# The order of a pair of blocks in an edge network with segment sums

## What was changed

The hidden output's full copy has four buffers of its own, where there were two for four chunks, and the sums have two banks and two buffers. On TensorE two blocks make one loop step: `M1(b)`, `M2(b-1)`, `M1(b+1)`, `AGG(b-2)`, `AGG(b-1)`, `M2(b)`, with the reads of the window table in front of `M1(b+1)` and the further windows of both blocks in one branch after the first set of `M2(b)`. On ScalarE the next block's `E_HI` stands in front of `HIDDEN`, on VectorE its `E_LO` in front of `HID_LO`. VectorE's transpose of the edges comes inside the message, between its additions and its splits, and both sums of a pair are added one after the other. The parts of the diff left out fit the callers outside the loop to this.

```diff
--- before.py
+++ after.py
@@ -110,7 +110,6 @@
         eT = sb("eT", [P, KF, EB])
         eT_hi = [sb(f"eT_hi{i}", [P, KF, EB], F32R) for i in range(2)]
         eT_lo = [sb(f"eT_lo{i}", [P, KF, EB], F32R) for i in range(2)]
-        hid = sb("hid", [P, 2, EB])
         hid_hi = [sb(f"hid_hi{i}", [P, KH, EB], F32R) for i in range(2)]
         hid_lo = [sb(f"hid_lo{i}", [P, KH, EB], F32R) for i in range(2)]
         hg = [sb(f"hg{i}", [P, J, F]) for i in range(2)]
@@ -125,10 +124,14 @@
         part_id = sb("part_id", [P, 1])
         part_i = sb("part_i", [P, 1], I32)
         part_q = sb("part_q", [P, 1])
-        summed = sb("summed", [P, FQ])
+        summed = [sb(f"summed{i}", [P, FQ]) for i in range(2)]
         ident = sb("ident", [P, P])
         dst_i = sb("dst_i", [P, 2, EB], I32)
         dst_f = sb("dst_f", [P, 2, EB])
+        hid_01 = sb("hid_01", [P, 2, EB])
+        hid_23 = dst_i[:, :, :].bitcast(F32)
+        hid = [hid_01[:, 0, :], hid_01[:, 1, :], hid_23[:, 0, :], hid_23[:, 1, :]]
         src_i, src_f = (
             h_sb[:, 4 * n:4 * n + 4, :].rearrange("p t f -> p (t f)").rearrange("p (c e) -> p c e", c=2)
@@ -163,8 +166,7 @@
         psH = [bank(f"psH{i}", [P, EB]) for i in range(3)] + psT[0:1]
         psM = [bank(f"psM{q}", [P, 2, F]) for q in range(2)]
-        psA = bank("psA", [P, PIECES, FQ])
-        H_BANK = [0, 1, 2, 3]
+        psA = [psT[1][:, 0:PIECES * FQ].rearrange("p (c f) -> p c f", c=PIECES), bank("psA", [P, PIECES, FQ])]
         src_banks = [psM[q][:, :, :].rearrange("p a b -> p (a b)") for q in range(2)]
         dst_banks = [psT[k][:, :] for k in range(KF)]
...
@@ -434,7 +436,7 @@
                                                 start=False, stop=(k == KF - 1))
                     last.then_inc(m1_done, 1)
-            def M2(b, par, kind, first=False, sets=J):
+            def M2(b, par, kind, first=False, sets=J, after_one=None):
                 hi, lo = w2[kind]
                 pe.wait_ge(hlo_done, 4 * b + 4)
                 for j in range(sets):
@@ -448,6 +450,8 @@
                         last = nc.tensor.matmul(ps, hid_lo[par][:, k, c], hi[:, k, :],
                                                 start=False, stop=(k == KH - 1))
                     last.then_inc(m2_done, 1 if j + 1 < sets else 1 + J - sets)
+                    if j == 0 and after_one is not None:
+                        after_one()
             extra = pe.alloc_register("pe_further_windows")
             pe.reg_mov(extra, 0)
@@ -456,26 +460,32 @@
                 for j in range(sets):
                     for t in range(P // Q):
-                        last = nc.tensor.matmul(psA[t * Q:(t + 1) * Q, :, :], s[:, j, :],
+                        last = nc.tensor.matmul(psA[par][t * Q:(t + 1) * Q, :, :], s[:, j, :],
                                                 msg_top[par][:, j, :, t * FQ:(t + 1) * FQ],
                                                 start=(j == 0), stop=(j == sets - 1), tile_position=(0, t * Q))
                 return last
-            def AGG(b, par, first=False, sets=J):
-                more = pe.value_load(win_row[0:1, bass.ds(4 * b + 1, 1)], min_val=0, max_val=NW - 1)
-                before = pe.snap(extra, min_val=0, max_val=BLOCKS * NW)
+            def further(b):
+                return pe.value_load(win_row[0:1, bass.ds(4 * b + 1, 1)], min_val=0, max_val=NW - 1)
+            def so_far():
+                return pe.snap(extra, min_val=0, max_val=BLOCKS * NW)
+            def AGG(b, par, before=None, sets=J):
                 pe.wait_ge(mlo_done, 2 * b + 2)
                 pe.wait_ge(sel_done, b + 1)
-                if not first:
-                    pe.wait_ge(added, b)
+                if before is not None:
+                    pe.wait_ge(added, b - 1)
                     pe.wait_ge(addedx, before + 1)
                 sum_window(par, sel[par], sets).then_inc(agg_done, 1)
-                return before, more
-            def AGGX(b, par, state, sets=J):
-                before, more = state
+            def AGGX(b, par, more, sets=J):
+                before = so_far()
                 with pe.If(more > 0):
                     with pe.Fori(1, more + 1) as w:
                         pe.wait_ge(added, b + 1)
@@ -496,25 +506,40 @@
             M1(2, 0, "e")
             M2(1, 1, "e")
             pe.wait_ge(wrow_in, 16)
-            state = AGG(0, 0, first=True)
-            AGGX(0, 0, state)
+            more = further(0)
+            AGG(0, 0)
+            AGGX(0, 0, more)
+            any_more = pe.alloc_register("pe_any_further_window")
             with pe.Fori(0, LOOP) as i:
-                for u in range(2):
-                    b = 2 * i + 3 + u
-                    M1(b, 1 - u, "e")
-                    state = AGG(b - 2, 1 - u)
-                    M2(b - 1, u, "e")
-                    AGGX(b - 2, 1 - u, state)
+                b = 2 * i + 3
+                M1(b, 1, "e")
+                M2(b - 1, 0, "e")
+                more_1, more_0, before = further(b - 2), further(b - 1), so_far()
+                pe.reg_add(any_more, more_1, more_0)
+                pair_more = pe.snap(any_more, min_val=0, max_val=2 * NW)
+                M1(b + 1, 0, "e")
+                AGG(b - 2, 1, before)
+                AGG(b - 1, 0, before)
+                def rest():
+                    with pe.If(pair_more > 0):
+                        AGGX(b - 2, 1, more_1)
+                        AGGX(b - 1, 0, more_0)
+                M2(b, 1, "e", after_one=rest)
             b = BLOCKS - 1
+            more, before = further(b - 2), so_far()
             M1(b, 1, "e", sets=JL)
-            state = AGG(b - 2, 1)
+            AGG(b - 2, 1, before)
             M2(b - 1, 0, "e")
-            AGGX(b - 2, 1, state)
+            AGGX(b - 2, 1, more)
             M2(b, 1, "e", sets=JL)
             for par, sets in ((0, J), (1, JL)):
-                state = AGG(b - 1 + par, par, sets=sets)
-                AGGX(b - 1 + par, par, state, sets)
+                more, before = further(b - 1 + par), so_far()
+                AGG(b - 1 + par, par, before, sets)
+                AGGX(b - 1 + par, par, more, sets)
             pe.wait_ge(wlo_done, 3)
             for g in range(GROUPS + 1):
@@ -565,11 +590,11 @@
                 for m in chunks:
                     act.wait_ge(m1_done, 4 * b + m + 1)
                     n = sets * P
-                    nc.scalar.activation(hid_hi[par][:, m, 0:n], psH[H_BANK[m]][:, 0:n], ACT.Relu,
+                    nc.scalar.activation(hid_hi[par][:, m, 0:n], psH[m][:, 0:n], ACT.Relu,
                                          bias=b1[kind][:, m:m + 1])
-                    if first < 2 or m >= 2:
-                        act.wait_ge(hlo_done, 4 * b + m - 1)
-                    nc.scalar.activation(hid[:, m % 2, 0:n], psH[H_BANK[m]][:, 0:n], ACT.Relu,
+                    if first < 2:
+                        act.wait_ge(hlo_done, 4 * b + m - 3)
+                    nc.scalar.activation(hid[m][:, 0:n], psH[m][:, 0:n], ACT.Relu,
                                          bias=b1[kind][:, m:m + 1]).then_inc(hfull_done, 1)
             def MSG_HI(b, par):
...
@@ -640,8 +665,8 @@
             with act.Fori(0, LOOP) as i:
                 for u in range(2):
                     b = 2 * i + 3 + u
+                    E_HI(b + 1, u)
                     HIDDEN(b, 1 - u, "e")
-                    E_HI(b + 1, u)
                     MSG_HI(b - 1, u)
             b = BLOCKS - 2
@@ -722,21 +747,20 @@
                     if m == 0 and not first:
                         dve.wait_ge(m2_done, 4 * b - 4)
                     n = sets * P
-                    nc.vector.tensor_tensor(hid_lo[par][:, m, 0:n], hid[:, m % 2, 0:n],
+                    nc.vector.tensor_tensor(hid_lo[par][:, m, 0:n], hid[m][:, 0:n],
                                             hid_hi[par][:, m, 0:n].bitcast(F32), ALU.subtract).then_inc(hlo_done, 1)
-            def MSG(b, half, par):
+            def PRE(b, half, par):
                 for q in range(2):
                     dve.wait_ge(m2_done, 4 * b + 2 * q + 2)
                     if q == 0:
                         dve.wait_ge(gathered[par], 16 * J * half + 16 * J)
                     nc.vector.tensor_tensor(pre[q][:, :, :], psM[q][:, :, :], hg[par][:, 2 * q:2 * q + 2, :],
                                             ALU.add).then_inc(pre_done, 1)
+            def MSG_REST(b, par, sets):
                 dve.wait_ge(mhi_done, 2 * b + 2)
-                MSG_REST(b, par, J)
-            def MSG_REST(b, par, sets):
                 m, top = msg[par], msg_top[par]
                 for c, done in ((0, mmid_done), (1, mlo_done)):
                     if c == 1:
...
@@ -774,22 +799,25 @@
                     dve.wait_ge(agg_done, b - 1)
                 nc.vector.tensor_tensor(sel[par][:, :, :], ids, wanted(b), ALU.is_equal).then_inc(sel_done, 1)
-            def sum_pieces():
```

(99 more changed lines are left out.)

## What the kernel has to compute

```python
def _mlp2(x, W1, b1, W2, b2):
    return jax.nn.relu(x @ W1 + b1) @ W2 + b2
...
e = _mlp2(edge_feat, We1, be1, We2, be2)
msg = jax.nn.relu(node_feat[src] + e)
out_h = jax.ops.segment_sum(msg, dst, num_segments=N_NODES)
out = _mlp2((1.0 + eps[0]) * node_feat + out_h, Wn1, bn1, Wn2, bn2)
...
h = jnp.maximum(_layernorm(x, axis=-1), 0.0)
x = x + _L0_gnn_ref(h, edge_attr_256, ...)
```

## Baseline

| | before |
|---|---|
| median of 3 runs | 2049.42 us |
| the profiled execution, its time | 2050.63 us |
| its span | 2048.8 us |
| TensorE (PE) busy | 1997.9 us, 98% |
| VectorE (DVE) busy | 1637.3 us, 80% |
| ScalarE (ACT) busy | 1220.5 us, 60% |
| GpSimd (POOL) busy | 849.5 us, 41% |
| TensorE busy, 0 to 120 us | 88.67 us |
| TensorE busy, 120 to 1950 us | all of it |
| TensorE busy, 1950 to 2049 us | 79.23 of 99 us |
| granted TensorE clock, 120 to 1950 us | 1.00 |

### One profiled run, no edit

How to read it: one execution, slowest core, us unless ns; L and a number is a source line. 1 busy time by engine, 2 the same in 40 slices (tenths; PEclk the granted TensorE clock), 3 DMA queues, 4 the chain that set the end, 5 groups by cost and what they waited for, 6 DMA issues and landing times.

```text
span 2048.8 us, 45776 instructions
## 1 busy us (share of the span) xinstructions
PE 1997.9 (98%) x14584; PEld 1740.9 (85%) x14585; DVE 1637.3 (80%) x2412; ACT 1220.5 (60%) x1847; POOL 849.5 (41%) x828
## 2 busy tenths in 40 slices
PE   4899999999999999999999999999999999999969
PEld 4788888888888888888888888888888888888858
DVE  9788888788788888878888887887888888788875
ACT  4665665666566566566656656665665665666544
POOL 4543443444444344444434444444443444444410
PEclk9999999999999999999999999999999999999989
DMA  7455554444444444444444444444444444444322
GB/s 176 108 106 104 95 100 94 82 87 94 85 84 91 90 82 88 96 82 85 93 88 83 91 92 82 87 92 87 84 92 90 82 88 95 83 85 94 69 62 81
DMA packets 396737, 186.03 MB, mean 91 GB/s; under 512 B 363684, under 2 KB 375024, under 8 KB 396722
## 3 DMA queue, kind: packets, MB, share of 16 engines
q1 hardware_dynamic: 362962, 99.03, 26.8%
q0 software_dynamic: 31104, 84.98, 17.5%
q10 hardware_dynamic: 2656, 1.84, 0.4%
HBM read 177.95 MB, written 5.19 MB: 89 GB/s over the span
## 4 chain that ended last, share of the span: by engine, by line
PE 95%; DVE 2%; DMA 1%; SPq 1%; issue 0%; ACT 0%; ACTq 0%; POOL 0%; DVEq 0%; POOLq 0%
PE psM L446 17%; PE psM L448 15%; PE psM L447 15%; PE psH L433 11%; PE psH L431 11%; PE psH L432 11%; PE psT L433 4%; PE psT L431 4%; PE psT L432 4%; PE psA L459 4%; DVE xh L863 1%; DMA xh<-in_x_dram 0%; DMA h_rows<-h_sb 0%; DVE acc L944 0%; SPq L276 0%
## 5 line engine op out<-in xcount | busy, mean ns | idle before, releaser
L369 POOL DMA_INDIRECT hg<-h_rows,idx_now x648 | 796.9, 1230 | 281.6 <-issue 154.0
L446 PE MATMUL psM<-w2e_hi,hid_hi 128*128 128x256 f32 x2580 | 741.1, 287 | 7.0 <-DVE pre L733 7.0
L447 PE MATMUL psM<-w2e_lo,hid_hi 128*128 128x256 f32 x2580 | 724.7, 281 | 0.0
L448 PE MATMUL psM<-w2e_hi,hid_lo 128*128 128x256 f32 x2580 | 724.6, 281 | 0.0
L579 ACT ACTIVATE msg<-pre 128x512 f32<-128x512 f32 x322 | 203.4, 632 | 547.6 <-DVE pre L733 547.6
L725 DVE TENSOR_TENSOR hid_lo<-hid,hid_hi 128x512 fp32r<-128x512 f32 x664 | 439.8, 683 | 105.5 <-ACT hid L572 104.9
L446 PEld LDWEIGHTS psM<-w2e_hi,hid_hi 128*128 128x128 f32 x2580 | 486.8, 189 | 33.5 <-issue 33.5
L744 DVE TENSOR_TENSOR msg<-msg 128x1024 f32<-128x1024 f32 x324 | 395.4, 1220 | 141.1 <-ACT msg L579 123.6
L447 PEld LDWEIGHTS psM<-w2e_lo,hid_hi 128*128 128x128 f32 x2580 | 487.3, 189 | 0.0
L448 PEld LDWEIGHTS psM<-w2e_hi,hid_lo 128*128 128x128 f32 x2580 | 487.0, 189 | 0.0
L572 ACT ACTIVATE hid<-psH,b1e 128x512 f32<-128x512 f32 x486 | 331.5, 682 | 149.9 <-DVE hid_lo L725 149.9
(11 more groups left out here) (113 smaller groups left out, 1625.7 us busy)
## 6 DMA issues: line engine op xcount, KB each, us to landing
e_in<-in_edge_attr_dram SPq DMA_DIRECT2D x644, 128.0 KB, 4.1
hg<-h_rows,idx_now POOLq DMA_INDIRECT x648, 3.6
h_rows<-h_sb SPq DMA_DIRECT2D x5, 512.0 KB, 3.0
h_sb<-xh SPq DMA_DIRECT2D x16, 160.0 KB, 4.9
out_dram<-pre SPq DMA_DIRECT2D x9, 256.0 KB, 2.1
xh<-in_x_dram SPq DMA_DIRECT2D x4, 512.0 KB, 7.1
hg<-in_x_dram SPq DMA_DIRECT2D x4, 512.0 KB, 4.2
hg<-in_L_gnn_We_dram ACTq DMA_DIRECT2D x4, 128.0 KB, 2.7
```

The costliest lines, as they stand in the source:

```text
L369: pool.indirect_dma_start(out=hg[par][:, j, :], out_offset=None, in_=htab, in_offset=bass.IndirectOffsetOnAxis(ap=idx_now[par][:, j:j + 1] ...
L446: nc.tensor.matmul(ps, hid_hi[par][:, k, c], hi[:, k, :], start=(k == 0), stop=False)
L447: nc.tensor.matmul(ps, hid_hi[par][:, k, c], lo[:, k, :], start=False, stop=False)
L448: last = nc.tensor.matmul(ps, hid_lo[par][:, k, c], hi[:, k, :], start=False, stop=(k == KH - 1))
```

## On the chip

The kernel now needs 0.98% less time.

The kernel after takes 2029.1 us (median of 4 runs, 2028.67 to 2030.25), the kernel before 2049.23 us on the same chip (4 runs). The ratio is 0.9902, 95% interval 0.989 to 0.9914: 20.1 us less. The forecast was 2037.5 us with a range of 2028 to 2049, so the time lies inside the range, 1 us above its lower end.

What follows compares the result with a forecast made beforehand. The prediction took TensorE to bound the loop. Fewer visits to the sums save 15 us, the register reads give back 3 us, leaving 12 us less: 2037.5 us forecast, range 2028 to 2049.

Steps and rivals of the forecast that it cites:

- the mis-sized term: TensorE's loop: one visit to the window sums goes per pair of blocks, about 0.19 us in each of 79 rounds, 15 us less.
- The register reads: Two window-table reads standing together in front of a first layer on TensorE: 0.04 us a pair, 3 us given back.
- The forecast's rival: Two reads and the branch inside the second layer starve TensorE's queue, net 0.3 us a pair, about 2073 us; slower 0.11.
- The message comes in time: VectorE splits the message at 1007.7, the second sum's turn comes at about 1009.2: 1.5 us left, no wait.
- The other parts: Four buffers and the earlier edge split take waits off VectorE and ScalarE, which the end doesn't see.
- The start: Order changes a little before the loop, as in the tail; nothing taken for them, give or take 3 us.

## Afterwards

### Why the prediction was right, and where it was too small

**The cause is one visit to the sums less per pair of blocks, in a loop where TensorE never idles.** The loop's pair of blocks went from 23.854 to 23.561 us, which is 0.293 us in each of 79 rounds, 23.1 us; the kernel gained 20.1 us (2049.23 to 2029.1) and lost about 3 in its start. With the two sums taken apart again, each register read directly in front of its own sum and all the rest of the change kept, the pair took 23.853 us and the kernel 2053.58 us beside 2049.19 of the kernel before. With the pairing alone put in the kernel before, the pair took 23.559 us and the kernel 2026.49 us beside 2050.91. With one more visit a pair and no matmul more, the kernel took 2053.06 us beside 2050.91. Undone, done alone and added again, the visit moves the time each time by about what its seams show.

**A visit was sized at 0.19 us and is 0.29 us.** This is the mis-sized term. The forecast took two late starts, 0.09 us in front of the small matmuls and 0.10 us between the first two large ones behind them, 15 us in all. It counted the 0.46 us from the sum's first start to the second layer's as matmul time that stays. But 0.10 us of that is paid once a visit too: with two sums back to back, the second starts 0.35 us after the first, and only the last one takes 0.46 us. The two sums of a pair took 0.914 us before and take 0.812 us now; a sum cut in two halves with large matmuls between them took 0.10 us more than in one piece. The trace of before held it, in the single starts of the 16 small matmuls: they come four at a time, the fours 0.10, 0.086 and 0.085 us apart, so a fifth four would have started 0.35 us in, and the second layer started 0.46 us in.

**The register reads were charged 3 us and cost nothing where they stand.** TensorE reads from the window table how many further windows each block spans, and the change puts both reads of a pair in front of its second first layer. The forecast gave no measurement for that charge, and no run shows it: behind the reads the first layer starts after the usual 0.12 us, and with the reads moved directly in front of the sums a pair took 23.57 us against 23.56 us. The forecast's rival was that two reads and a branch inside the second layer starve TensorE's queue, for 0.3 us a pair. The branch costs nothing there (the start behind it comes after the usual 0.12 us). Two reads can cost as much at another place: with the sums apart and the reads at the front of the loop step, right behind the jump back, the pair took 24.21 us against 23.85 with each read in front of its sum, 0.36 us and some 28 us in all. The change doesn't use that place.

**The message comes in time.** The forecast had VectorE finish the message 4.5 us after it begins its second addition, with the transpose inside, and 1.5 us before the second sum. Measured were 4.54 us (1005.62 to 1010.16) and 1.3 us, the second sum starting at 1011.48.

**The other parts take waits off engines that the end doesn't see,** as the forecast had it. With the four buffers, the earlier edge split and the transpose inside the message the pair takes 23.561 us, without them 23.559 us. They aren't needed for the pairing either: without them the edge split still ends 0.55 us before its use.

**The start was taken as nothing, give or take 3 us, and cost about 3.** The new order of VectorE puts five splits, where there were two, before the additions that free the second layer's banks. TensorE's wait there grew from 2.10 to 5.52 us, the granted clock stayed at the lower level up to 70.9 us and not 69.0, and the loop began 2.9 us later. With these additions moved up the wait was 1.86 us, the clock stayed at 1.00, and the kernel took 2025.94 us beside 2049.19.

The two smaller misses cancel each other, which is luck: the 3 us charged for the reads didn't come, and about 3 us for the start did. So 15 - 3 = 12 us was forecast and 23 - 3 = 20 us came, and the 8 us between them are the visit's size. The mechanism was right; the range held the time because it was wide, by 1 us at that end.

**What in the visit costs.** In one run the sums were done over the whole array in place of four groups of 32 columns. The sum then started 0.24 us after the last large matmul and not 0.33. From the second sum's first start to the second layer's second one nothing was lost (1.51 us, which is a sum of 1.39 us and a usual start of 0.12), where 0.20 us is lost with tiles. So nearly all of the visit's 0.3 us come with the tiles: 0.09 us in front and 0.2 us behind. The Trainium skill, TensorEngine Tiling (Array Packing), section Key Properties, says that changing the tiling mode drains TensorE, and gives no time. This case's traces agree with it, by these 0.09 and 0.2 us. They don't prove that it is a drain: the run without tiles also widened the weights from 32 to 128 columns and made the sum four times as long (1.39 us for 0.35), which could cover a fixed time. That run kept the change from float32 to bf16 and back, and some 0.02 us a visit were left for it.

### What to carry to other kernels

Where TensorE is busy all the time, look at the starts on either side of a small group of matmuls of another tile shape: each visit paid 0.3 us here beside its matmuls, whatever stood in its queue. Put such groups together, one visit for two blocks, as soon as the data of the second is there in time. Work out too what the new order does to the start of the kernel, where it cost 3 of 23 us here, and look where register reads fall: right behind a loop's jump two of them cost 0.36 us a round, at two other places nothing. And when late starts are counted, take the whole stretch up to where the pace is the usual one again: a single late gap can stand behind an early start.

### What the runs showed of the hardware that was not expected

- Part of a visit's price hides in the small group's own time. Sixteen small matmuls in column tiles hold up a group like them for 0.35 us, and a large matmul for 0.46 us.
- The price comes with the column tiles: 0.3 us a visit with them, some 0.02 us in the one run without them, with the change between float32 and bf16 in both.
- Satisfied waits and branches cost nothing at a seam without a change of tile. From the first layer to the second, with a wait between, the starts are 0.23 us and then 0.12 us apart; from the second layer to the next first layer, with a branch and the loop's jump between in the kernel before, 0.12 us.
- The same two register reads cost 0.01 us a pair or less in front of the sums and between two layers, and 0.36 us at the loop's front. Whether the jump, the reads or the two together make TensorE late there was not separated.
